# Masked 16-wide attention: the causal mask added by PE into the row scores, the maxima of two heads in one instruction

### What does this kernel compute?

```
qkv = x @ W_qkv + b_qkv                       # 16 heads of 16
scores = einsum('bhqd,bhkd->bhqk', q, k) / sqrt(16)
scores = where(causal, scores, -inf)
attn = softmax(scores, axis=-1)
out = einsum('bhqk,bhkd->bhqd', attn, v)
y = out @ W_out + b_out
```

### What does the change do?

In stage a's row steps, each of the two row products no longer ends its accumulation; four bf16 products follow (`mask_rows`), which add the causal tile to the last 128 keys of both heads: for the halves i = 0, 1 of the mask's 128 query rows and for g = 0, 1, 64 rows of the identity against 64 rows of the causal tile, on the row group of g. Both are kept twice, once per row group (`ident_half`, `causal_half`). The maxima of both heads are then taken by the one plain instruction that stage c uses, which waits for both. The tile `later` and its set-up go. `load_constants` issues four more DMAs of 64 KB, ahead of x, and makes two more casts. `MAXIMA`, the count of maxima per quad, is 8 in both stages.

```diff
--- before.py
+++ after.py
@@ -45,6 +45,8 @@
         self.ident = self.sb("ident", [P, P], F32)
         self.identb = self.sb("identb", [P, P], BF16)
         self.causal = self.sb("causal", [P, P], BF16)
+        self.ident_half = self.sb("ident_half", [P, 2, P], BF16)
+        self.causal_half = self.sb("causal_half", [P, 2, P], BF16)
         self.mhalf = self.sb("mhalf", [P, NQ], F32)
         self.wide = ctx.enter_context(nc.psum_tensor("wide", [P, 4, 512], F32))
         self.bank = [self.wide[:, i, :] for i in range(4)]
@@ -135,12 +137,16 @@
     x_in, mask_in, cast = c.sem("x_in"), c.sem("mask_in"), c.sem("cast")
     with ExitStack() as ctx:
         mask = ctx.enter_context(nc.sbuf_tensor("mask", [P, P], F32))
+        halves = ctx.enter_context(nc.sbuf_tensor("halves", [P, 2, 2, P], F32))
         block = nc.Block()
         with block:
             @block.sync
             def _(sp):
                 sp.dma_start(c.ident[:, :], a["ident"]).then_inc(mask_in, 16)
                 sp.dma_start(mask[:, :], a["causal"]).then_inc(mask_in, 16)
+                for g in range(2):
+                    for k, src in enumerate((a["ident"], a["causal"])):
+                        sp.dma_start(halves[P // 2 * g:P // 2 * (g + 1), k, :, :], src.rearrange("(i r) n -> r i n", i=2)).then_inc(mask_in, 16)
                 sp.dma_start(before[:, :], a["before"]).then_inc(mask_in, 16)
                 sp.dma_start(iota[:, :], a["iota"].partition_broadcast(P)).then_inc(mask_in, 16)
                 sp.dma_start(c.x[:, :, :], a["x"].rearrange("b (q p) d -> p (b q) d", p=P)).then_inc(x_in, 16)
@@ -148,9 +154,11 @@
 
             @block.vector
             def _(v):
-                v.wait_ge(mask_in, 64)
+                v.wait_ge(mask_in, 128)
                 nc.vector.tensor_copy(c.identb[:, :], c.ident[:, :]).then_inc(cast, 1)
                 nc.vector.tensor_copy(c.causal[:, :], mask[:, :]).then_inc(cast, 1)
+                nc.vector.tensor_copy(c.ident_half[:, :, :], halves[:, 0, :, :]).then_inc(cast, 1)
+                nc.vector.tensor_copy(c.causal_half[:, :, :], halves[:, 1, :, :]).then_inc(cast, 1)
 
             @block.gpsimd
             def _(g):
@@ -604,7 +612,7 @@
     NQUAD = B * BQ
     VW = 32
     PAIR, ROWS = 64, 48
-    MAXIMA = 16 if causal else 8
+    MAXIMA = 8
 
     def keys(qt):
         return (qt + 1) * P if causal else S
@@ -627,15 +635,12 @@
         vq = [sb(f"vq{i}", [P, 4, NQ, VW]) for i in range(2)]
         oT = sb("oT", [P, S])
         rinv = sb("rinv", [P, NQ, 4])
-        if causal:
-            later = sb("later", [P, S])
         m_loaded = [sem(f"m_loaded{s}") for s in range(4)]
         rows_done, max_ready, split, max_turned, mT_ready = (
             sem(n) for n in ("rows", "max", "split", "max_turned", "mT"))
         cols_done, exp_done, cut, pv_done, oT_ready, o_turned, rinv_ready, o_ready = (
             sem(n) for n in ("cols", "exp", "cut", "pv", "oT", "o_turned", "rinv", "o"))
-        spare, spare_v, prepared, held, ident_ready, zeroed, later_ready = (
-            sem(n) for n in ("spare", "spare_v", "prepared", "held", "ident", "zeroed", "later_ready"))
+        spare, prepared, held, ident_ready = (sem(n) for n in ("spare", "prepared", "held", "ident"))
         rpair = [c.wide[:, 2 * s:2 * s + 2, :] for s in range(2)]
         cbank, obank = c.bank[4:7], c.bank[7]
         TM_AT, TQ_AT = 4, 13
@@ -680,8 +685,22 @@
                         pe.wait_ge(max_ready, MAXIMA * n + MAXIMA // 8 * (2 * qt + slot - 1))
                     w = keys(qt)
                     for g in range(2):
-                        nc.tensor.matmul(rpair[slot][:, g, 0:w], half(qs[s], g, ROWS)[:, slot, qt * P:(qt + 1) * P],
-                                         half(ks[s], g, ROWS)[:, slot, 0:w], start=True, stop=True).then_inc(rows_done, 1)
+                        mm = nc.tensor.matmul(rpair[slot][:, g, 0:w], half(qs[s], g, ROWS)[:, slot, qt * P:(qt + 1) * P],
+                                              half(ks[s], g, ROWS)[:, slot, 0:w], start=True, stop=not causal)
+                        if not causal:
+                            mm.then_inc(rows_done, 1)
+                    if causal:
+                        mask_rows(qt, slot)
+
+                def mask_rows(qt, slot):
+
+                    for i in range(2):
+                        for g in range(2):
+                            r = PAIR * g
+                            mm = nc.tensor.matmul(rpair[slot][:, g, qt * P:(qt + 1) * P], c.ident_half[r:r + PAIR, i, :],
+                                                  c.causal_half[r:r + PAIR, i, :], start=False, stop=i == 1)
+                            if i == 1:
+                                mm.then_inc(rows_done, 1)
 
                 def ring_free(n, at, first, following):
 
@@ -827,8 +846,6 @@
 
             @block.gpsimd
             def _(g):
-                if causal:
-                    g.memset(later[:, 0:S - P], 0.0).then_inc(zeroed, 1)
                 g.memset(mparts[:, :, :].bitcast(F32), 0.0).then_inc(prepared, 1)
                 g.memset(vq[0][:, :, :, :], 1.0).then_inc(prepared, 1)
                 g.memset(vq[1][:, :, :, :], 1.0).then_inc(prepared, 1)
@@ -889,17 +906,9 @@
                     p = 2 * qt + slot
                     if p == 0 and reused:
                         v.wait_ge(split, 2 * n - 2)
-                    if causal:
-                        for g in range(2):
-                            v.wait_ge(rows_done, 16 * n + 2 * p + (g + 1))
-                            hold(v, spare_v)
-                            tile = rpair[slot][:, g, 0:keys(qt)]
-                            nc.vector.tensor_tensor_reduce(tile, tile, later[:, S - keys(qt):S], 1.0, -3e38, ALU.add, ALU.max,
-                                                           rmax[s % 2][:, qt, 2 * slot + g:2 * slot + g + 1]).then_inc(max_ready, 1)
-                    else:
-                        v.wait_ge(rows_done, 16 * n + 2 * p + 2)
-                        nc.vector.tensor_reduce(rmax[s % 2][:, qt, 2 * slot:2 * slot + 2], rpair[slot][:, :, 0:keys(qt)], AX.X, ALU.max
-                                                ).then_inc(max_ready, 1)
+                    v.wait_ge(rows_done, 16 * n + 2 * p + 2)
+                    nc.vector.tensor_reduce(rmax[s % 2][:, qt, 2 * slot:2 * slot + 2], rpair[slot][:, :, 0:keys(qt)], AX.X, ALU.max
+                                            ).then_inc(max_ready, 1)
 
                 def divide_quad(b, s, n):
                     v.wait_ge(o_turned, n + 1)
@@ -921,10 +930,6 @@
                             divide_quad(pb, ps, n - 1)
 
                 nc.vector.tensor_copy(identr[:, :], c.ident[:, :]).then_inc(ident_ready, 1)
-                if causal:
-                    nc.vector.tensor_copy(later[:, S - P:S], c.causal[:, :]).then_inc(later_ready, 1)
-                    v.wait_ge(later_ready, 1)
-                    v.wait_ge(zeroed, 1)
                 for s in range(2):
                     for qt in range(NQ):
                         for slot in range(2):
```

### Where does the old version spend its time?

One profiled execution on the slowest core, in us unless ns is written; L12 is line 12 of the kernel. 1 busy time (PEld: TensorE's weight loads), 2 busy tenths in 40 slices (PEclk: granted clock), 3 DMA queues, 4 the chain that ended last, 5 costly groups with the idle time before them and its releaser, 6 DMA issues. The chain is left out here.

```text
span 2412.6 us, 40960 instructions
## 1 busy us (share of the span) xinstructions
PE 1918.9 (80%) x12002; PEld 1488.2 (62%) x12002; DVE 1653.0 (69%) x3825; ACT 1086.5 (45%) x2394; POOL 818.4 (34%) x842
## 2 busy tenths in 40 slices
PE   5698752999999477887588699999979409999980
PEld 3344352999999343333466567777769309999980
DVE  5557566888888757883778477777744418888865
ACT  1246511444444114775100167777743017777750
POOL 3123321555555310000256477777710240000005
PEclk9659865999999687999789899999989559999995
DMA  4322100000000051220244422322263345555523
GB/s 139 112 63 74 30 8 26 27 17 26 26 17 9 23 177 45 69 66 8 79 114 127 151 79 90 110 99 97 92 211 121 111 169 199 217 217 217 216 79 99
DMA packets 100498, 232.67 MB, mean 96 GB/s; under 512 B 14457, under 2 KB 39929, under 8 KB 95297
## 3 DMA queue, kind: packets, MB, share of 16 engines
q1 hardware_dynamic: 93888, 218.59, 26.5%
q0 software_dynamic: 3072, 8.39, 1.1%
q10 hardware_dynamic: 3456, 4.72, 0.7%
HBM read 157.46 MB, written 72.88 MB: 95 GB/s over the span
## 5 line engine op out<-in xcount | busy, mean ns | idle before, releaser
L549 POOL TENSOR_SCALAR d_att_probs<-d_att_probs,d_att_rinv 128x128 f32<-128x128 f32 (+3 forms) x256 | 276.4, 1085 | 116.5 <-DVE d_att_rinv L560 115.9
L1427 DVE SCALAR_TENSOR_TENSOR b_acc<-bank,b_gates,b_acc 128x256 f32<-128x256 f32 x512 | 212.5, 477 | 42.9 <-PE bank L1342 42.8
L1395 POOL TENSOR_TENSOR b_moe_act_low<-b_moe_act,b_moe_act_high 128x512 fp32r<-128x512 f32 x136 | 175.8, 1293 | 177.5 <-ACT b_moe_act_high L1372 177.5
L447 PE MATMUL wide<-d_att_k,d_att_q 128*128 128x128 f32 (+3 forms) x512 | 183.9, 442 | 16.1 <-DMA d_att_k<-k_dram 16.1
L2008 PE MATMUL wide<-e_moe_hT_high,e_moe_w_high 128*128 128x256 f32 x644 | 183.4, 285 | 12.6 <-DVE e_moe_w_low L2078 12.6
L500 ACT ACTIVATE d_att_probs<-wide,d_att_nmax 128x128 f32<-128x128 f32 (+3 forms) x256 | 136.2, 532 | 112.6 <-DVE d_att_nmax L555 112.6
L2008 PE MATMUL wide<-e_moe_hT_low,e_moe_w_high 128*128 128x256 f32 x644 | 183.2, 284 | 0.0
L2008 PE MATMUL wide<-e_moe_hT_high,e_moe_w_low 128*128 128x256 f32 x644 | 183.1, 284 | 0.0
L901 DVE TENSOR_REDUCE c_att_rmax<-wide 128x2 f32<-128x1024 f32 x128 | 155.1, 1222 | 39.0 <-PE wide L683 38.0
L2078 DVE TENSOR_TENSOR e_moe_w_low<-e_moe_w,e_moe_w_high 128x768 fp32r<-128x768 f32 x161 | 151.2, 954 | 20.6 <-ACT e_moe_w_high L2038 18.0
L2141 POOL DMA_INDIRECT e_out_got<-y_slots,e_pos x32 | 31.6, 986 | 393.6 <-PEq L2135 384.4
(11 more groups left out here) (358 smaller groups left out, 5797.5 us busy)
## 6 DMA issues: line engine op xcount, KB each, us to landing
e_moe_w<-in_e_w SPq DMA_DIRECT2D x23, 2688.0 KB, 9.8
q_dram<-d_in_rot SPq DMA_DIRECT2D x64, 256.0 KB, 3.5
d_att_q<-q_dram SPq DMA_DIRECT2D x16, 1024.0 KB, 4.9
o_dram<-d_att_o SPq DMA_DIRECT2D x64, 256.0 KB, 2.0
d_out_oT<-o_dram SPq DMA_DIRECT2D x16, 1024.0 KB, 5.6
b_moe_w<-in_b_w SPq DMA_DIRECT2D x17, 512.0 KB, 3.3
e_moe_h<-h_slots SPq DMA_DIRECT2D x23, 256.0 KB
y_slots<-e_moe_y SPq DMA_DIRECT2D x23, 256.0 KB, 10.1
```

Source lines behind the costliest of these rows:

```text
L447: nc.tensor.matmul(stile[qt], qs[s][:, u, qt * P:(qt + 1) * P], ks[s][:, 0, 0:w], start=True, stop=False)
L549: g.tensor_scalar(tile, tile, rinv[:, j, qt:qt + 1], None, ALU.mult).then_inc(scaled, 1)
L1395: g.tensor_tensor(ap[1][:, u % 4, :], act[:, u % 4, :], ap[0][:, u % 4, :], ALU.subtract).then_inc(act_low, 1)
L1427: nc.vector.scalar_tensor_tensor(out=tile, in0=y, scalar=gate, in1=tile, op0=ALU.mult, op1=ALU.add).then_inc(acc_done, 1)
```

### What were the times without the change?

| | us |
|---|---|
| median of 3 runs | 2428.89 |
| lowest, highest run | 2406.31, 2429.57 |
| the profiled execution, its own time | 2414.52 |
| its span, first to last instruction | 2412.6 |
| granted PE clock, mean over the span | 0.878 |
| PE, DVE, ACT, POOL busy | 1918.9, 1653.0, 1086.5, 818.4 |

### What did the forecast say?

PE's own stream bounds stage a's attention at low clock, nobody alone at full clock. Terms +2 +15 +3 +0 = +20 us give 2434.5 on the profiled execution, 2449 on the median; forecast 2438 us, range 2407 to 2468.

### Faster or slower?

The changed kernel takes 2401.2 us, the median of 19 runs; but for one of 7507 us, whose cause is open, they lie between 2394.6 and 2411.5. The kernel before, run beside it and counted with its earlier runs, has a median of 2446.1 (2406.3 to 2454.1). The ratio leaves out each run more than 1.5% above the fastest of its kernel, and the kernel before has many such at 2445 to 2455; between the medians it would be 0.982.

A forecast was written before the change was run, and what follows sets the result against it.

The forecast's parts named there:

- What bounds the kernel: Stage a's attention: PE's own stream is the bound at the low clock, nobody alone at full clock.
- Part 1, DVE: Stage a's maxima: DVE gains 1.3 us a quad, worth nothing at low clock, 0.2 us a quad at full clock.
- Part 2, PE, full clock: Fast quads: masks cost 0.20 us a step, 0.6 a quad after pauses, less 0.2 from maxima; +3 us.
- Part 2, PE, low clock: Slow quads: masks cost 0.36 us a step, 2.2 us a quad after pauses; +15 us.
- x 7: Stage a's loop: the low-clock cost of 2.2 us a quad counted for seven slow quads, giving +15 us.
- Rival B: Stage a: denser PE brings the full clock earlier; four quads moved give -3 us, six -14; chance 0.20.
- The prologue: The 16 row steps before stage a's loop: no change, 0, between -2 and +3 us.
- The base: Whole kernel: profiled execution 2414.5 us, median of the runs shown 2428.9, spread 23 us; forecast stands between the two sums.
- Part 3: Constants at the start: four more DMA issues on SP ahead of x delay it; +2 us.
- A: Masks show their weight loads, 0.54 us a step in the slow quads; 2443 to 2465 us; chance 0.23.
- C: Clock stays low to the end of stage a; +40 us more, 2475 us; chance 0.05.
- D: DVE is the bound in both parts of stage a, masks hidden; -16 us, 2398 us; chance 0.07.

The follow-up runs named there:

- e1: Kernel before with stage a's plain maxima of two heads, no mask in the row scores and no added loads; 2442.3 us, ratio 1.0095.
- e2: Kernel before with the change's mask products and loads added, the fused maxima per head kept; 2414.0 us, ratio 0.984.
- e9: Kernel of e1 with the row products of quads 2 to 5 issued twice; 2431.5 us, ratio 0.9988.
- e7: Kernel before with the row products of quads 2 to 5, made in quads 0 to 3 of the loop, issued twice; 2399.5 us, ratio 0.9886.
- e5: Kernel before with twelve idle products on PE between stage a's projection and attention; 2432.1 us, ratio 1.0028.
- e8: Changed kernel with the four added loads behind x and twelve idle products ending the projections of stages a and c; 2400.6 us, ratio 0.9878.
- e11: Changed kernel with the four added loads behind x and the row products of quads 2 and 3 issued twice; 2399.0 us, ratio 0.9888.

### Why was the prediction wrong?

**What bounds the kernel**: right. The slow part is PE's own stream, and the cheap maxima alone (e1) did not shorten it.

**Part 1, DVE**: 0.2 us a quad at full clock was too little. By e2 against the changed kernel it is 0.4, by e9's two quads against the kernel before 0.2 to 0.4.

**Part 2, PE, full clock**: the step cost 0.14, not 0.20, and the masks lengthen a quad by 0.4 us (e2) as against my 0.6. With the maxima's 0.4 the sum is 0, not +3.

**Part 2, PE, low clock, the step that failed**: "8 x 0.36 = 2.9 us a quad; of the 1.1 us of pauses 0.7 takes some of it up, 2.2 remain, x 7". The price was 0.24, which by the same working gives 1.2 us a quad; quad 0 measured 1.0. The larger error is "x 7". The kernel before has six slow quads, so the count was one too high, but above all I took it as given, though it is a result of PE's stream, which the change alters: one slow quad is left, and five moved to the full clock. From the first copy to the sixth that is 17.4 us less, where the term says +15. e7 shows the cause without masks and without cheap maxima: more products in the loop's first quads, and the clock is up before the first copy.

**Rival B** was the right one. I had priced it at -3 us for four quads moved and -14 for six; five moved, and with the cheaper masks the profiled execution came out 14 us lower. I gave it 0.20, and set the forecast and the range by the other case. My argument against it, that PE was dense for long and stayed slow, used PE's busy time, and this does not order the kernels by their clock: e1 was busy 61 of 66 us and stayed at 0.57, e7 57 of 66 us and got 0.95.

**The prologue**: my 0 holds. From the first rows to the first columns of the loop it takes 15.61 us before (90.46 to 106.07) and 15.25 after (91.02 to 106.27).

**The base.** The profiled execution of before lay among the fastest runs of its kernel, and the three runs that I had already showed two groups (2406, 2429). With more runs the median went to 2446. A spread of 23 us was itself a reading: something in the kernel has two outcomes, and a change can settle which. That in the slower groups stage a stays slow for longer fits their lower grant, the changed kernel's single group, e1 (2443, slow throughout) and e5 (2428, slow through eight copies), but no trace of the kernel before in such a run was taken: it is inferred.

**Part 3**: 2.9 us at the statistics, not 2. Of these only 0.6 were left at the first rows of the attention (90.46 against 91.02 us); e8 and e11 gained nothing that can be measured by moving the loads.

**Rivals A, C, D**: A fell with the measured step, D with e1. What C describes, a clock that stays low to the end of the stage, happened in e1, not in the changed kernel.

What stays open: what it is in the added products that raises the clock (their number, their columns or the pauses that they fill), and why the clock falls in e1 and e9 and not in the kernel before at 10.2 us a quad. e1's pause of 0.48 us explains nothing by itself: the kernel before has one of 0.47 at full clock too (225.22 us). Each kernel has one trace, of one execution.

### What carries over to other kernels?

Where the granted clock changes inside a loop of equal steps, the number of steps at the low clock is an outcome of the PE stream; price a change on it at both counts before adding its cost per step. Products that PE adds on a stream with pauses can pay by the clock alone, and the place matters: here they paid in the loop that was slow (e7), not in the gap before it (e5). Run the kernel before often enough to see its groups before taking one execution as the base.

### What did the runs show of the hardware?

Two rounds of 64-row bf16 products of 128 columns, both row halves side by side, cost 0.14 us at full clock and 0.24 at the low one, weights included, though the second round's weights go to the rows that the first is using. Streaming alone is 0.12 and 0.24 by the earlier trace rows. The rule of the Trainium skill ("TensorE: Matmul & The Clock Gate", section "The mechanism") that I weighed in the prediction, that a load overlaps matmuls in flight only when its row group differs, would have each round show its load; with the 0.10 us of the earlier trace rows that is an estimate of 0.32 at full clock, and it is not borne out here. The same section also lets a load run ahead when it goes to a background weight buffer, which would fit; no run here tests it.

PE's busy share in the profile does not order the kernels by the clock they get: 0.93 busy with a grant of 0.55 (before), 0.91 with 0.97 (changed), 0.86 with 0.95 (e7), 0.95 with 0.50 (e5), all from 126 to 192 us.
